# Last tile's quantised down input transposed by TensorE, with new engine orders

## The diff under test

Tile 2, the last to come to its down projection, no longer has its quantised input turned by DMA. TensorE transposes it in two halves of eight 128x128 blocks into PSUM, and ScalarE copies each half to the place that the DMA wrote to. The down projection becomes two steps of eight matmuls, so that `c_q` of tile 2 stands between those of tile 3. The lists of all engines are new. In the queue's list the context (`l_ctx`), the query weights and the output weights (`l_o`) stand earlier against the rest, and two quarters of the up weights stand ahead of `x_kst@1` where one did. The spare matmuls fall from 219 to 152. (The new list of TensorE is broken into lines here.)

```diff
             "sp": """...
-                l_xT.0@0 l_k.0@0 l_k.1@0 l_v@0 l_xT.1@0 l_had@0 l_k.3@0 l_k.2@0 l_xT.0@1 l_ff.0.0@0 l_q@0
-                l_ctx@0 l_ff.0.1@0 l_ff.0.2@0 l_ff.0.3@0 l_xT.1@1 x_kst@0 l_o@0 l_ctx@1 l_x@1 l_ff.1.0@0 l_x@0
-                x_kst@1 l_ff.1.1@0 l_ff.1.2@0 l_ff.1.3@0 x_stack.0.0@0 x_stack.0.1@0 x_stack.1.0@0 x_stack.1.1@0
+                l_xT.0@0 l_k.0@0 l_k.1@0 l_v@0 l_had@0 l_xT.1@0 l_k.2@0 l_ctx@0 l_xT.1@1 l_k.3@0 l_xT.0@1 l_q@0
+                l_ff.0.0@0 l_ff.0.1@0 l_ff.0.2@0 l_ff.0.3@0 l_o@0 l_ctx@1 x_kst@0 l_x@0 l_ff.1.0@0 l_x@1 l_ff.1.1@0
+                x_kst@1 l_ff.1.2@0 l_ff.1.3@0 x_stack.0.0@0 x_stack.0.1@0 x_stack.1.0@0 x_stack.1.1@0 t_load.2.0@0
...
-                c_q.1@3 c_q.0@2 c_q.1@2 c_store@3 c_store@2""",
+                c_store@3 c_store@2""",
             "pe": """...
-                x_q.3@0 x_k.0@1/2 x_k.1@1 x_k.2@1 t_sum.0@0/11 x_o.0@0/1 x_o.1@0 x_k.3@1 x_v.0@1/3 x_v.1@1 x_v.2@1
-                x_v.3@1 x_q.0@1/0 x_q.1@1 t_sum.1@0/6 s_max.0@0/2 x_q.2@1 x_q.3@1 s_max.1@0/3 s_max.2@0/2
-                s_max.3@0/1/43 s_max.4@0/0 x_o.0@1/3/1 s_max.5@0/1 s_max.6@0/2 s_max.7@0/0 x_o.1@1 s_mT@0/5/1
-                s_max.0@1/1/19 s_max.1@1/0/13 s_max.2@1/1/4 s_scores.0@0/2 s_scores.1@0/0/5 s_max.3@1/1/3 t_sum.2@0/8
+                x_q.3@0 x_k.0@1/2 x_k.1@1 x_k.2@1 t_sum.0@0/4 x_o.0@0/1 x_o.1@0 x_k.3@1 x_v.0@1/3 x_v.1@1 x_v.2@1
+                x_v.3@1 x_q.0@1/0 x_q.1@1 t_sum.1@0/10 s_max.0@0/1 x_q.2@1 x_q.3@1 s_max.1@0/3 s_max.2@0/2
+                s_max.3@0/1/33 s_max.4@0/0 x_o.0@1/3/1 s_max.5@0/1 s_max.6@0/2 s_max.7@0/0 x_o.1@1 s_mT@0/7
+                s_max.0@1/3/18 s_max.1@1/0 s_max.2@1/3 s_max.3@1/1 s_scores.0@0/2 s_scores.1@0/0/1 t_sum.2@0/8
...
-                c_dT.0@2/3 c_zT.0@3/0 c_zT.1@3/1 c_H.0@3/2/4 c_H.1@3/0 c_dT.1@2/1/5 c_H.0@2/3 c_H.1@2/1/6 c_dn@3/8/44
-                c_dn@2/6""",
+                c_dT.0@2/2/3 c_zT.0@3/0 c_zT.1@3/1 c_H.0@3/2/4 c_H.1@3/0 c_dT.1@2/1 c_H.0@2/3 c_H.1@2/1/2
+                c_dn.0@3/5/44 c_q.0@2/10 c_dn.1@3 c_q.1@2/7 c_dn.0@2/6/1 c_dn.1@2""",
             "act": """...
-                c_zT.1@3 c_dT.1@2 c_round@3 c_round@2""",
+                c_zT.1@3 c_dT.1@2 c_round@3 c_round@2 c_q.0@2 c_q.1@2""",
...
+        def by_transfer(i):
+
+            return i != LT
...
-                def c_dn(self, i):
-                    p, r = i % 2, i // 2
-                    fill_begins(pe, "dn", i)
-                    pe.wait_ge(tern_made, 3 * QUARTERS)
-                    for c in range(FC):
-                        if c % (FC // 2) == 0:
-                            after(pe, qdT_made[c // (FC // 2)][p], r)
+                def c_q(self, i, k):
+                    p, r = i % 2, i // 2
+                    u = f"q{k}"
+                    fill_begins(pe, u, i)
+                    after(pe, qd_made[p], r, k + 1)
+                    for c in range(FC // 2):
+                        last = tr(region(u, i).bitcast(BF16)[:, c * P:(c + 1) * P],
+                                  qd[p][:, (FC // 2 * k + c) * P:(FC // 2 * k + c + 1) * P], ident16[:, :])
+                    fill_ends(last, u, i)
+
+                def c_dn(self, i, k):
+                    p, r = i % 2, i // 2
+                    if k == 0:
+                        fill_begins(pe, "dn", i)
+                        pe.wait_ge(tern_made, 3 * QUARTERS)
+                    if by_transfer(i):
+                        after(pe, qdT_made[k][p], r)
+                    else:
+                        after(pe, qdT_copied, 0, k + 1)
+                    for c in range(FC // 2 * k, FC // 2 * (k + 1)):
                         last = mm(region("dn", i)[:, 0:D], qdT[p][:, c, :], downT[:, c, :], start=c == 0, stop=c == FC - 1)
-                    fill_ends(last, "dn", i)
+                    if k == 1:
+                        fill_ends(last, "dn", i)
...
+                def c_q(self, i, k):
+                    p = i % 2
+                    unit_filled(act, f"q{k}", i)
+                    copy(qdT[p][:, FC // 2 * k:FC // 2 * (k + 1), :].rearrange("p c t -> p (c t)"),
+                         region(f"q{k}", i).bitcast(BF16)).then_inc(qdT_copied.sem, 1)
```

More of the change, by code:

```diff
@@ L171, in decoder_layer @@
         orders = {
-            "sp": """l_xT.0@0 l_k.0@0 l_k.1@0 l_v@0 l_xT.1@0 l_had@0 l_k.3@0 l_k.2@0 l_xT.0@1 l_ff.0.0@0 l_q@0
-                l_ctx@0 l_ff.0.1@0 l_ff.0.2@0 l_ff.0.3@0 l_xT.1@1 x_kst@0 l_o@0 l_ctx@1 l_x@1 l_ff.1.0@0 l_x@0
-                x_kst@1 l_ff.1.1@0 l_ff.1.2@0 l_ff.1.3@0 x_stack.0.0@0 x_stack.0.1@0 x_stack.1.0@0 x_stack.1.1@0
-                t_load.2.0@0 t_load.2.1@0 t_load.2.2@0 t_load.2.3@0 s_mT@0 x_stack.0.0@1 x_stack.0.1@1 s_mT@1
-                x_stack.1.0@1 x_stack.1.1@1 s_mT@2 c_q.0@0 c_q.1@0 s_mT@3 c_q.0@1 c_q.1@1 c_store@0 c_store@1 c_q.0@3
-                c_q.1@3 c_q.0@2 c_q.1@2 c_store@3 c_store@2""",
@@ L178, in decoder_layer @@
-            "pe": """x_k.0@0/3 x_k.1@0 x_v.0@0/1 x_v.1@0 x_v.2@0 x_k.2@0 x_v.3@0 x_k.3@0 x_q.0@0/0 x_q.1@0 x_q.2@0
-                x_q.3@0 x_k.0@1/2 x_k.1@1 x_k.2@1 t_sum.0@0/11 x_o.0@0/1 x_o.1@0 x_k.3@1 x_v.0@1/3 x_v.1@1 x_v.2@1
-                x_v.3@1 x_q.0@1/0 x_q.1@1 t_sum.1@0/6 s_max.0@0/2 x_q.2@1 x_q.3@1 s_max.1@0/3 s_max.2@0/2
-                s_max.3@0/1/43 s_max.4@0/0 x_o.0@1/3/1 s_max.5@0/1 s_max.6@0/2 s_max.7@0/0 x_o.1@1 s_mT@0/5/1
-                s_max.0@1/1/19 s_max.1@1/0/13 s_max.2@1/1/4 s_scores.0@0/2 s_scores.1@0/0/5 s_max.3@1/1/3 t_sum.2@0/8
[L183 to L197, removed]
-                c_dT.0@2/3 c_zT.0@3/0 c_zT.1@3/1 c_H.0@3/2/4 c_H.1@3/0 c_dT.1@2/1/5 c_H.0@2/3 c_H.1@2/1/6 c_dn@3/8/44
-                c_dn@2/6""",
@@ L200, in decoder_layer @@
-            "act": """t_abs.0.0@0 x_k.3@0 t_abs.0.1@0 t_abs.0.2@0 x_q.3@0 t_abs.0.3@0 t_sign.0.0@0 t_sign.0.1@0
+            "sp": """l_xT.0@0 l_k.0@0 l_k.1@0 l_v@0 l_had@0 l_xT.1@0 l_k.2@0 l_ctx@0 l_xT.1@1 l_k.3@0 l_xT.0@1 l_q@0
+                l_ff.0.0@0 l_ff.0.1@0 l_ff.0.2@0 l_ff.0.3@0 l_o@0 l_ctx@1 x_kst@0 l_x@0 l_ff.1.0@0 l_x@1 l_ff.1.1@0
+                x_kst@1 l_ff.1.2@0 l_ff.1.3@0 x_stack.0.0@0 x_stack.0.1@0 x_stack.1.0@0 x_stack.1.1@0 t_load.2.0@0
+                t_load.2.1@0 t_load.2.2@0 t_load.2.3@0 s_mT@0 x_stack.0.0@1 x_stack.0.1@1 s_mT@1 x_stack.1.0@1
+                x_stack.1.1@1 s_mT@2 c_q.0@0 c_q.1@0 s_mT@3 c_q.0@1 c_q.1@1 c_store@0 c_store@1 c_q.0@3 c_q.1@3
+                c_store@3 c_store@2""",
@@ new lines, in decoder_layer @@
+            "pe": """x_k.0@0/2 x_k.1@0 x_v.0@0/1 x_v.1@0 x_v.2@0 x_k.2@0 x_k.3@0 x_v.3@0 x_q.0@0/0 x_q.1@0 x_q.2@0 x_q.3@0 x_k.0@1/2 x_k.1@1 x_k.2@1 t_sum.0@0/4 x_o.0@0/1 x_o.1@0 x_k.3@1 x_v.0@1/3 x_v.1@1 x_v.2@1 x_v.3@1 x_q.0@1/0 x_q.1@1 t_sum.1@0/10 s_max.0@0/1 x_q.2@1 x_q.3@1 s_max.1@0/3 s_max.2@0/2 s_max.3@0/1/33 s_max.4@0/0 x_o.0@1/3/1 s_max.5@0/1 s_max.6@0/2 s_max.7@0/0 x_o.1@1 s_mT@0/7 s_max.0@1/3/18 s_max.1@1/0 s_max.2@1/3 s_max.3@1/1 s_scores.0@0/2 s_scores.1@0/0/1 t_sum.2@0/8 s_max.4@1/3 s_scores.2@0/2 s_pv.0@0/4 s_max.5@1/1 s_scores.3@0/3 s_scores.4@0/0 s_pv.1@0/9 s_max.6@1/3 s_scores.5@0/2 s_max.7@1/0 s_scores.6@0/1 s_pv.2@0/9/8 s_mT@1/8 s_max.0@2/0 s_scores.7@0/3/7 s_max.1@2/2 s_max.2@2/1 s_pv.3@0/5 s_max.3@2/3 s_max.4@2/1 s_max.5@2/2/1 s_scores.0@1/3 s_out@0/0 s_scores.1@1/1 s_scores.2@1/3 s_scores.3@1/2 s_max.6@2/1 s_scores.4@1/0 s_max.7@2/3 s_pv.0@1/9 s_pv.1@1/4 s_mT@2/5 s_scores.5@1/2 s_max.0@3/1 s_scores.6@1/3 s_scores.7@1/0 s_max.1@3/2 s_pv.2@1/7 s_pv.3@1/6 s_max.2@3/0 d_hT@0/7 s_out@1/3 s_scores.0@2/1 s_scores.1@2/0 d_hx@0/8 s_scores.2@2/1 s_max.3@3/3 s_scores.3@2/0 s_pv.0@2/9 s_max.4@3/1/2 d_qx@0/8 s_max.5@3/0 s_max.6@3/3 c_gate.0@0/2 c_up.0@0/1 c_gate.1@0/0 d_hT@1/8 c_up.1@0/3 s_scores.4@2/2 d_hx@1/4 s_scores.5@2/1 s_scores.6@2/3 s_pv.1@2/5 s_scores.7@2/2 s_pv.2@2/7 d_qx@1/4/1 s_pv.3@2/6 c_gate.0@1/2 c_up.0@1/1 c_gate.1@1/0 c_up.1@1/3 c_dT.0@0/1 c_dT.1@0/2 c_dT.0@1/0 c_H.0@0/3 c_H.1@0/1 c_dT.1@1/2 c_Z.0@1/0 c_Z.1@1/2 s_max.7@3/3 s_out@2/1 c_zT.0@1/0/10 s_mT@3/9 c_zT.1@1/1 c_H.0@1/0 c_H.1@1/1 s_scores.0@3/3 c_dn.0@0/8 c_dn.1@0 s_scores.1@3/3 s_scores.2@3/0 s_scores.3@3/2 s_scores.4@3/1 s_pv.0@3/10 s_scores.5@3/0 s_pv.1@3/11 s_scores.6@3/1 c_dn.0@1/8 c_dn.1@1 d_hT@2/9 s_scores.7@3/0 d_hx@2/6 s_pv.2@3/9 s_pv.3@3/11 d_qx@2/10/4 s_out@3/2 c_gate.0@2/3 c_up.0@2/1 c_gate.1@2/0/5 d_hT@3/9 d_hx@3/10 c_up.1@2/2/2 d_qx@3/6/5 c_gate.0@3/1 c_up.0@3/3 c_gate.1@3/0 c_up.1@3/1 c_dT.0@3/2 c_dT.1@3/0 c_Z.0@3/2 c_Z.1@3/1 c_dT.0@2/2/3 c_zT.0@3/0 c_zT.1@3/1 c_H.0@3/2/4 c_H.1@3/0 c_dT.1@2/1 c_H.0@2/3 c_H.1@2/1/2 c_dn.0@3/5/44 c_q.0@2/10 c_dn.1@3 c_q.1@2/7 c_dn.0@2/6/1 c_dn.1@2""",
@@ L201, in decoder_layer @@
+            "act": """x_k.3@0 t_abs.0.0@0 t_abs.0.1@0 t_abs.0.2@0 x_q.3@0 t_abs.0.3@0 t_sign.0.0@0 t_sign.0.1@0
                 t_sign.0.2@0 t_sign.0.3@0 t_abs.1.0@0 x_k.3@1 x_s0.0@0 x_s0.1@0 x_s1.0@0 x_s1.1@0 t_abs.1.1@0
-                t_abs.1.2@0 t_abs.1.3@0 x_q.3@1 t_sign.1.0@0 t_sign.1.1@0 t_sign.1.2@0 t_sign.1.3@0 t_abs.2.0@0
```

(35 more changed lines are left out.)

## The computation

```python
def act_quant(x):
    scale = 127.0 / jnp.clip(jnp.max(jnp.abs(x), axis=-1, keepdims=True), EPS)
    q = jnp.clip(jnp.round(x * scale), -128.0, 127.0) / scale
    return x + jax.lax.stop_gradient(q - x)

def weight_quant(w):
    scale = jnp.clip(jnp.mean(jnp.abs(w)), EPS)
    q = jnp.clip(jnp.round(w / scale), -1.0, 1.0) * scale
    return w + jax.lax.stop_gradient(q - w)

def h_bitlinear(x, w):
    xq = act_quant(fwht(x))
    wq = weight_quant(w)
    return jnp.einsum('bsh,oh->bso', xq, wq)
...
gate = h_bitlinear(hidden_states, w_gate)
up = h_bitlinear(hidden_states, w_up)
return h_bitlinear(jax.nn.silu(gate) * up, w_down)
```

## Where the time went without the edit

| | before |
|---|---|
| time, median of 3 runs | 256.89 us (254.66 to 257.47) |
| time of the profiled execution | 254.94 us |
| span of its slowest core | 253.2 us (the others 243.9 to 252.2) |
| TensorE matmul busy | 88% |
| VectorE / ScalarE / GpSimd busy | 69% / 57% / 9% |
| mean granted TensorE clock, that core | 0.944 |
| chain of waits: TensorE / DMA / VectorE / ScalarE | 30% / 22% / 17% / 13% |
| spare identity matmuls in TensorE's list | 219 |

### Profiler output for the unedited kernel

The page is one execution under the profiler, slowest core; times in us unless marked ns, Lnnn a source line. Parts: engine busy times, 40 slices in busy tenths (PEclk is TensorE's granted clock), DMA queues, the critical chain, the costliest instruction groups (busy, mean ns, idle before and its releaser), DMA issues.

```text
span 253.2 us, 4303 instructions; the slowest of 8 cores (243.9 to 253.2 us)
## 1 busy us (share of the span) xinstructions
PE 223.5 (88%) x1779; PEld 160.1 (63%) x1781; DVE 173.8 (69%) x274; ACT 144.3 (57%) x150; POOL 23.8 (9%) x28
## 2 busy tenths in 40 slices
PE   7699997999499978888999999998969887999881
PEld 6488885488387555455675555997436553689730
DVE  3440547587678978999999798475565667935753
ACT  0005463949609779999866685473973532573400
POOL 0000901961000010000000000000010000000000
PEclk9798899988869988999999999999999999999999
DMA  5999998579992970531700000021070100000442
GB/s 86 229 344 333 330 153 285 223 153 334 250 179 48 326 294 1 105 68 38 132 1 3 0 3 0 4 53 36 0 127 0 44 1 0 0 3 0 85 83 83
DMA packets 35146, 28.08 MB, mean 111 GB/s; under 512 B 30252, under 2 KB 31148, under 8 KB 33208
## 3 DMA queue, kind: packets, MB, share of 16 engines
q1 hardware_dynamic: 34960, 27.73, 41.9%
q10 hardware_dynamic: 168, 0.09, 0.1%
HBM read 19.36 MB, written 1.05 MB: 81 GB/s over the span
## 4 chain that ended last, share of the span: by engine, by line
PE 30%; DMA 22%; DVE 17%; ACT 13%; SPq 7%; issue 5%; POOL 5%; POOLq 0%; DVEq 0%; ACTq 0%
DMA c_in<-in_ctx 9%; PE psum L647 8%; PE psum L676 6%; DMA up_mem<-in_L_ffn_w_up 5%; PE psum L708 4%; DMA up_mem<-in_L_ffn_w_down 4%; DVE ffn_mem L1106 4%; DVE mneg L1024 3%; DMA ffn_mem<-ffn_mem 3%; POOL kst_in L1147 3%; ACT upT L749 3%; SPq L451 3%; PE psum L522 2%; ACT ffn_mem L716 2%; PE psum L668 2%
## 5 line engine op out<-in xcount | busy, mean ns | idle before, releaser
L1024 DVE TENSOR_REDUCE mneg<-psum 128x4 f32<-128x1024 f32 x32 | 37.7, 1214 | 2.5 <-PE psum L563 2.3
L716 ACT ACTIVATE ffn_mem<-psum 128x1024 f32<-128x1024 f32 (+2 forms) x24 | 20.7, 882 | 23.3 <-PE psum L668 10.1
L522 PE MATMUL psum<-x_mem,w_mem 128*128 128x256 f32 x96 | 25.6, 434 | 3.1 <-DMA w_mem<-in_L_attn_Wk 3.1
L522 PE MATMUL psum<-OT,w_mem 128*128 128x256 f32 x96 | 25.9, 434 | 0.0
L522 PEld LDWEIGHTS psum<-x_mem,w_mem 128*128 128x128 f32 x96 | 20.8, 220 | 7.1 <-issue 3.6
L522 PEld LDWEIGHTS psum<-OT,w_mem 128*128 128x128 f32 x96 | 21.1, 224 | 4.2 <-issue 0.6
L275 PE MATMUL psum<-ident 128*128 128x128 bf16 x219 | 18.1, 223 | 2.7 <-DVE mp L1030 1.4
L563 PE MATMUL psum<-kst,w_mem 96*128 96x256 bf16 x128 | 19.3, 282 | 0.8 <-DVE mp L1030 0.4
L275 PEld LDWEIGHTS psum<-ident 128*128 128x128 bf16 x219 | 14.6, 100 | 8.4 <-issue 3.4
L581 PE MATMUL psum<-w_mem,kst 98*128 98x512 bf16 x64 | 18.4, 383 | 1.6 <-DMA w_mem<-mp 0.7
L1106 DVE TENSOR_TENSOR ffn_mem<-ffn_mem 128x1024 f32<-128x1024 f32 x16 | 18.9, 1220 | 0.1
(11 more groups left out here) (143 smaller groups left out, 385.3 us busy)
## 6 DMA issues: line engine op xcount, KB each, us to landing
ffn_mem<-in_L_ffn_w_gate SPq DMA_DIRECT2D x4, 1024.0 KB, 19.0
up_mem<-in_L_ffn_w_up SPq DMA_DIRECT2D x4, 1024.0 KB, 10.8
up_mem<-in_L_ffn_w_down SPq DMA_DIRECT2D x4, 1024.0 KB, 8.7
w_mem<-in_L_attn_Wk SPq DMA_DIRECT2D x4, 256.0 KB, 10.1
w_mem<-in_L_attn_Wv SPq DMA_DIRECT2D x1, 1024.0 KB, 11.7
w_mem<-in_L_attn_Wq SPq DMA_DIRECT2D x1, 1024.0 KB, 14.7
w_mem<-in_L_attn_Wo SPq DMA_DIRECT2D x1, 1024.0 KB, 6.8
out<-r SPq DMA_DIRECT2D x4, 256.0 KB, 2.0
```

The lines of the kernel that those rows point to most:

```text
L522: mm(region(u, n)[:, e * L:(e + 1) * L], wT[w][:, c, e * P:(e + 1) * P], xT[n][:, c, :], start=c == 0 and e % (BANK // L) == 0, stop=False ...
L716: return nc.scalar.activation(dst, src, ACT.Copy)
L1024: nc.vector.tensor_reduce(mneg[:, i % 2, GQ * g:GQ * (g + 1)], region(u, i).rearrange("p (h t) -> p h t", h=GQ), AX_X, ALU.max, negate=Tru ...
```

## Forecast, written ahead of the run

TensorE was taken as the limit at the end, VectorE and ScalarE as pacing the cross attention. Earlier transfers gave up to 5.0 us, partly given back: 4 us net of the tail, so 252.8 us, range 249.0 to 256.5 us.

## Measured

Change in run time: -2.6%.

The kernel took 249.94 us after the change (median of 4 runs, 249.28 to 251.14) against 257.18 us (median of 4 runs made with it). In one of the four runs before (269.9 us) and in many of those on the two chips further down, some cores ran at a lower granted clock and the time was longer, so the ratios and the ranges of times in this document are of the other runs. The ratio is 0.9738 with a 95% interval of 0.969 to 0.9786: 2.6% faster.

What follows compares the result with a forecast made beforehand.

Steps and rivals of the forecast that it cites:

- the titled part: At the kernel's end: 0.82 us of transfer wait removed, about 0.96 us of TensorE transposes added; nothing, or 0.1 to 0.4 us lost.
- its 4 us: Whole kernel: the gain expected net of the tail, after VectorE and ScalarE give back part of up to 5.0 us.
- the earlier transfers: At the start: output weights, second context and one more up-weight quarter issued before waits for kst transposes; up to 5.0 us gained.
- The wait for tile 3's half: At the kernel's end: TensorE's 0.93 us idle for the transposed half of tile 3, not taken away by the change.
- The wait for the output weights: At the attention output: weights come before TensorE asks, so its 1.58 us of idle is gone.
- The wait for the sum over the up weights: Early in the kernel: with earlier loads this sum should no longer hold TensorE for 3.43 us.
- VectorE and ScalarE give back a part: In the later cross attention: these engines set the pace and return part of up to 5.0 us, leaving 4 us.
- The spare matmuls: On TensorE: some 67 fewer, 0.06 us each, 4.0 us in all, fill waits that shrink too; not counted again.
- The strongest way to the other side: Cross attention bound by VectorE's maxima: both early waits return later, tail costs 0.4 us; time about 257.3 us.

## Afterwards

### Why the prediction was right, and where its steps were not

The prediction said 252.8 us in a range of 249.0 to 256.5 us, faster by over 1% with a chance of 0.66. The kernel took 249.94 us, 2.6% less than before. It was right in the direction and in where the gain lies, at the start and not in the titled part; the size was too small, and one of the two causes was not in it. That its 4 us came as near as they did is in part luck: it asked 5.0 us of the earlier transfers, which in the median core of the profiled pair brought the first sum 2.2 us forward, and it left out the order of ScalarE, which brought some 2 us more.

**The main cause.** The down weights reach ScalarE earlier, for two reasons, and the full gain needs both. The transfers in SyncE's list are issued earlier, so that TensorE's sum over the up weights came 2.2 us earlier in the median core (66.9 to 64.7 us). And ScalarE takes two signs of the up weights ahead of an exponential that waits for TensorE, so that the loads of the down weights begin 4.3 instead of 10.0 us after that sum. The kernel before with only these two took 247.0 to 248.9 us, and its mean core, the mean over cores whose granted clock was above 0.92, 244.0 against 250.8 us on its chip; the changed kernel with only ScalarE's entry put back took 254.6 to 256.7 us, a ratio to before of 0.9946 (0.9881 to 1.0011). With only the loads new the mean core gained 2.4 us, with only the loads old 2.5 us, with both new and the titled part left out 7.0 us. A part of that last figure is not the down weights: up to the first gate matmul the two gains are 4.1 and 1.7 us alone and 5.8 us together, and a part of the rest comes from transposes that took 4.4 to 5.2 us instead of 3.3 us in many cores with TensorE's old list and in none with the new one.

**The titled part: nothing, or 0.1 to 0.4 us lost.** Right. It was priced as 0.82 us of wait taken away and 0.96 us of transposes put in. The eight transposes of a half hold TensorE for 0.45 us in the chain of waits (237.45 to 237.90 us), 0.06 us each. The wait for tile 3's half, which the sum left as it was, grew from 0.93 to 1.46 us, without a cost: the half itself took 3.28 us in the chain, against 3.21 us before. The stretch from tile 3's first down matmul to the end of the last one is 7.98 to 8.08 us in the median core of every kernel that was profiled, with the titled part or without it. Put into the kernel before by itself, the titled part left the mean core at 250.5 us. The Trainium skill, in "TensorE: Matmul & The Clock Gate", Part 4: PE-mode transpose, says that the result of a transpose lands in PSUM, so that a copy has to follow, and gives about 275 ns for one of 128x128 in bf16. The copy is there in this trace, 1.02 us for eight blocks; the 275 ns are of one transpose's length, and in a row of eight each adds 56 ns, so the measured rate decides.

**The wait for the output weights, 1.58 us: gone.** Right on the slowest core. In the kernel before seven of eight cores had it, up to 3.49 us; after, no core has it.

**The wait for the sum over the up weights, 3.43 us: gone.** This step was mis-sized. It was taken as gone, 3.43 us on the slowest core, and there 1.55 us of it were left; in the median core it shrank from 4.67 to 2.23 us. One more quarter of the weights goes ahead of the second `kst` transpose, but the last two are still issued behind it, at 52.5 us as before, because the second `kst` did not come earlier (47.6 against 47.5 us). The diff showed the two quarters behind that entry; the prediction counted only the one ahead. The wait was also the wrong thing to price: in the kernel before with only the new loads and the signs first it was 5.55 us in the median core, longer than before, while the sum came at 63.1 us and the whole gain was there. A wait in front of the sum tells how early TensorE stood there, not how late the sum was.

**VectorE and ScalarE give back a part, so 4 us are left of 5.** This step failed, with the opposite sign. Nothing was given back between the first gate matmul and the end: that gap is 109.3 us before and 109.4 us after in the median core. Between the two sums 2.0 us more were gained (29.4 to 27.4 us). The prediction had the down loads only as a follower of the earlier sum; that ScalarE's list had changed order there, and that ScalarE had stood idle for 6.82 us in front of an exponential while signs behind it could have run, it did not look at. The full lists of ScalarE show the new order, and its timeline before showed the wait.

**The spare matmuls: not counted.** Right. With the old ones put back into the changed kernel its mean core was 244.3 us against 250.8 us before, so the gain stood without the 68 fewer; on the same chip the kernel before with only new loads and signs first had 244.0 us. A cost under 1 us is not ruled out.

**The strongest way to the other side** was that VectorE's maxima bind the cross attention and both waits come back later, 257.3 us. No run showed it: every kernel with both the new loads and the signs first kept the gain to the end. What came nearest was the changed kernel with ScalarE's entry put back. There the early first sum (64.4 us) was lost again before the sum over the down weights (97.5 us), through the late down loads and not through the maxima.

### What to carry to other kernels

When each engine walks through a fixed list, look for the longest wait in front of one entry and ask which entries behind it were ready and whose output frees a buffer for a transfer. One entry moved on a half-idle engine was worth more here than the rewritten end on the busiest one. Judge the name of a change by undoing only it: the rest of the diff may carry the whole result. And when two gains together look worth more than their sum (here 2.4 and 2.5 us alone, 7.0 us both), compare the kernels stage by stage before calling it so: up to the first gate matmul they simply added up, and a part of the excess was a stall in another place.
